# Decoder with two attentions and two routed layers: masks, keys and values in two row groups

## The edit

The mask matmul contracts over 64 rows instead of 128: one bank uses rows 0 to 63, the other rows 64 to 127, with weights `twice` (two stacked identities, side by side). The first attention's values are computed once for each tile of 128 tokens into one bank, and VectorE copies them, by sequence and head parity, into both halves of `v_x`, whose other entries are cleared once at the start. The context is transposed two tiles at a time, so that even tiles lie on rows 0 to 63 and odd tiles on rows 64 to 127; keys and values are computed from each half with its own copy of the weights, the keys and values of even tiles in one bank, those of odd tiles in the other. The order of steps is the same.

```diff
 # constants
+"twice": f((p % S)[:, None] == (p % S)[None, :])
 # banks taken
-"att_v": 2
+"att_v": 1
 # GpSimd, at the start
+            pool.memset(v_x, 0.0).then_inc(cleared, 1)
 # ScalarE
                 elif kind == "ctx_l":
-                    act.activation(ctxT[:], bank(u)[0:CD], ACT.Copy)...
+                    act.activation(ctxT[:], bank(u)[:, 0:2 * P], ACT.Copy)...
                 elif kind == "ctx_kv":
-                    full(u)
-                    act.activation(xkT[:], bank(u), ACT.Identity, bias=b_xk[:, 0:1])...
-                    full(u + 1)
-                    act.activation(xv[:, :, 0:D], tiles(bank(u + 1)), ACT.Copy)...
+                    for h in range(2):
+                        full(u + h)
+                        act.activation(xkT[:].rearrange("p (i h q) -> p h i q", i=2, h=2)[:, h],
+                                       bank(u + h)[:, 0:2 * P].rearrange("p (i q) -> p i q", i=2), ACT.Identity, bias=b_xk[:, 0:1])
+                        act.activation(xv[:].rearrange("p (i h) d -> p h i d", h=2)[:, h, :, 0:D],
+                                       bank(u + h)[:, 2 * P:4 * P].rearrange("p (i d) -> p i d", i=2), ACT.Copy)...
 # VectorE
                 elif kind == "att_v":
-                    for half in range(2):
-                        v = full(u + half)
-                        for i in range(4):
-                            ins = dve.tensor_tensor(v_x[:, 4 * half + i], tiles(v[:, i * D:(i + 1) * D]), tiles(vmask),
-                                                    ALU.mult)
-                        ins.then_inc(light_done[bank_of[u + half]], 1)
+                    v = full(u).rearrange("p (b t c) -> p b t c", b=TILES, t=TILES)
+                    v_seqs = v_x.rearrange("p (b s) t c -> p s b t c", s=2)
+                    for s in range(2):
+                        for a in range(2):
+                            heads = slice(a * 2 * HD, (a + 1) * 2 * HD)
+                            ins = dve.tensor_copy(v_seqs[a * S:(a + 1) * S, s, :, :, heads],
+                                                  v[s * S:(s + 1) * S, :, :, heads])
+                    ins.then_inc(light_done[bank_of[u]], 1)
 # TensorE
                 elif kind == "att_v":
-                        for i in range(4):
-                            seq = 4 * half + i
-                            for a in range(2):
-                                ins = pe.matmul(bank[a * S:(a + 1) * S, i * D:(i + 1) * D], xT_in[:, seq * S:(seq + 1) * S],
-                                                w_attn[:, 2 * D:3 * D], start=True, stop=True)
+                    for i in range(TILES):
+                        ins = pe.matmul(bank[:, i * D:(i + 1) * D], xT_in[:, i * P:(i + 1) * P], w_attn[:, 2 * D:3 * D],
+                                        start=True, stop=True)
                 elif kind == "ctx_l":
-                    for i in range(TILES):
-                        ins = pe.transpose(bank[0:CD, i * P:(i + 1) * P], ctx_l[:, i], ident)
+                    for i in range(2):
+                        ins = pe.transpose(bank[:, i * P:(i + 1) * P], ctx_l[:, 2 * i:2 * i + 2].rearrange("p t c -> p (t c)"),
+                                           ident)
                 elif kind == "ctx_kv":
-                    pe.matmul(bank, w_xk, ctxT[:], start=True, stop=True)...
-                    bank = take(u + 1)
-                    for i in range(TILES):
-                        ins = pe.matmul(bank[:, i * D:(i + 1) * D], ctxT[:, i * P:(i + 1) * P], w_xv, start=True, stop=True)
+                    for h, bank in enumerate(halves):
+                        pe.matmul(bank[:, 0:2 * P], w_xk[S * h:S * h + S], ctxT[S * h:S * h + S], start=True, stop=True)
+                    for i in range(2):
+                        for h, bank in enumerate(halves):
+                            ins = pe.matmul(bank[:, (2 + i) * D:(3 + i) * D], ctxT[S * h:S * h + S, i * P:(i + 1) * P],
+                                            w_xv[S * h:S * h + S], start=True, stop=True)
                 elif kind == "att_scores":
-                    for bank in halves:
-                        pe.matmul(bank, identb, causal, start=True, stop=False)
+                    for h, bank in enumerate(halves):
+                        heads = slice(S * h, S * h + S)
+                        pe.matmul(bank, twice[heads], causal[heads], start=True, stop=False)
```

More of the change, by code:

```diff
@@ L50 @@
             ("b_attn", P, 3), ("w_proj", P, D), ("b_proj", 1, D)]
-FFN_PACK = [("w_xk", CD, D), ("b_xk", P, 1), ("w_xv", CD, D), ("w_xq", P, D), ("b_xq", P, 1), ("b_xv", P, D),
+FFN_PACK = [("w_xk", P, D), ("b_xk", P, 1), ("w_xv", P, D), ("w_xq", P, D), ("b_xq", P, 1), ("b_xv", P, D),
             ("edges", P, 32), ("before", P, E * E)] + [
     x for st in (3, 6) for x in ((f"w_gate{st}", P, E), (f"b_gate{st}", P, E))]
-MASK_PACK = [("identb", P, P), ("causal", P, PAIRS * S), ("earlier", P, P), ("every", P, P)]
+MASK_PACK = [("identb", P, P), ("twice", P, P), ("causal", P, PAIRS * S), ("earlier", P, P), ("every", P, P)]
 def width(columns):
@@ L227, in merged_work @@
     return out
-LIGHT_USES = {"att_in": 1, "att_k": 1, "att_q": 1, "att_v": 2, "ctx_in": 1, "ctx_l": 1, "ctx_kv": 2, "att_scores": 2,
+LIGHT_USES = {"att_in": 1, "att_k": 1, "att_q": 1, "att_v": 1, "ctx_in": 1, "ctx_l": 1, "ctx_kv": 2, "att_scores": 2,
               "att_turn": 1, "att_values": 1, "att_out": 1, "ln_turn": 1, "router": 1, "route": 1, "rows_turn": 1,
@@ L327, in decoder @@
         w_xq, b_xq, w_xk, b_xk, w_xv, b_xv = (small[k] for k in ("w_xq", "b_xq", "w_xk", "b_xk", "w_xv", "b_xv"))
-        identb, causal, earlier, every = (small[k] for k in ("identb", "causal", "earlier", "every"))
+        identb, twice, causal, earlier, every = (small[k] for k in ("identb", "twice", "causal", "earlier", "every"))
         w_gate, b_gate = ({st: small[f"{k}{st}"] for st in (3, 6)} for k in ("w_gate", "b_gate"))
@@ L389, in decoder @@
         headsT = sb("headsT", [P, 2, SEQS, S])
-        ctxT = sb("ctxT", [CD, G])
+        ctxT = sb("ctxT", [P, 2 * P])
         gate_src = sb("gate_src", [P, TILES, 2, S])
@@ L749, in _ @@
                     full(u)
-                    act.activation(ctxT[:], bank(u)[0:CD], ACT.Copy).then_inc(light_done[bank_of[u]], 1)
+                    act.activation(ctxT[:], bank(u)[:, 0:2 * P], ACT.Copy).then_inc(light_done[bank_of[u]], 1)
                 elif kind == "ctx_kv":
                     k = g % 2
-                    full(u)
-                    act.activation(xkT[:], bank(u), ACT.Identity, bias=b_xk[:, 0:1]).then_inc(light_done[bank_of[u]], 1)
-                    full(u + 1)
                     if g == 0:
                         act.wait_ge(cleared, 3)
-                    act.activation(xv[:, :, 0:D], tiles(bank(u + 1)), ACT.Copy).then_inc(light_done[bank_of[u + 1]], 1)
+                    for h in range(2):
[3 more added lines that the diff above has]
+                        act.activation(xv[:].rearrange("p (i h) d -> p h i d", h=2)[:, h, :, 0:D],
+                                       bank(u + h)[:, 2 * P:4 * P].rearrange("p (i d) -> p i d", i=2),
+                                       ACT.Copy).then_inc(light_done[bank_of[u + h]], 1)
                 elif kind == "att_shift":
@@ L849, in _ @@
             dve.tensor_copy(mask_pack[:], mask_f32).then_inc(masks_done, 1)
-            dve.wait_ge(cleared, 3 + len(taken_e))
+            dve.wait_ge(cleared, 4 + len(taken_e))
             dve.wait_ge(small_in, 16)
@@ L1138, in _ @@
                 elif kind == "att_v":
[L1139 to L1142, removed]
-                        for i in range(4):
-                            seq = 4 * half + i
-                            for a in range(2):
-                                ins = pe.matmul(bank[a * S:(a + 1) * S, i * D:(i + 1) * D], xT_in[:, seq * S:(seq + 1) * S],
-                                                w_attn[:, 2 * D:3 * D], start=True, stop=True)
-                        ins.then_inc(light_full[bank_of[u + half]], 1)
+                    bank = take(u)
+                    read_out(("att_in", g))
+                    for i in range(TILES):
+                        ins = pe.matmul(bank[:, i * D:(i + 1) * D], xT_in[:, i * P:(i + 1) * P], w_attn[:, 2 * D:3 * D],
+                                        start=True, stop=True)
+                    ins.then_inc(light_full[bank_of[u]], 1)
                 elif kind == "ctx_in":
@@ L1162, in _ @@
                     pe.wait_ge(small_in, 16)
-                    for i in range(TILES):
-                        ins = pe.transpose(bank[0:CD, i * P:(i + 1) * P], ctx_l[:, i], ident)
+                    for i in range(2):
+                        ins = pe.transpose(bank[:, i * P:(i + 1) * P], ctx_l[:, 2 * i:2 * i + 2].rearrange("p t c -> p (t c)"),
+                                           ident)
                     ins.then_inc(light_full[bank_of[u]], 1)
                 elif kind == "ctx_kv":
```

(23 more changed lines are left out.)

## What the kernel has to compute

```python
def _L0_attn_ref(x, W_attn, b_attn, W_proj, b_proj):      # 16 heads of 8 channels, causal
    q, k, v = jnp.split(x @ W_attn + b_attn, 3, axis=-1)
    ...
    att = jnp.einsum('bhqd,bhkd->bhqk', q, k) * (1.0 / jnp.sqrt(jnp.float32(hd)))
    att = jax.nn.softmax(jnp.where(causal, att, -jnp.inf), axis=-1)
    y = jnp.einsum('bhqk,bhkd->bhqd', att, v)
    ...
def _L1_xattn_ref(query, key, value, Wq, bq, Wk, bk, Wv, bv):   # one head, 64-channel context
    q = query @ Wq + bq; k = key @ Wk + bk; v = value @ Wv + bv
    attn = jax.nn.softmax(jnp.einsum('bqe,bke->bqk', q, k), axis=-1)
    return jnp.einsum('bqk,bke->bqe', attn, v)

x = _layernorm(x + _L0_attn_ref(x, ...))
x = _layernorm(x + _L0_xattn_ref(x, ctx_512, tok, ...))    # all 8 experts for every token
x = _layernorm(x + _L0_ffn_ref(x, ...))                    # top 2 of 8 experts
x = _layernorm(x + _L1_attn_ref(x))                        # mean over earlier tokens
x = _layernorm(x + _L1_xattn_ref(x, ctx_512, ctx_512, ...))
x = _layernorm(x + _L1_ffn_ref(x, ...))                    # top 2 of 8 experts
```

## Where the time went without the edit

| | before |
|---|---|
| median of 3 runs | 824.86 us (820.14 to 825.03) |
| profiled execution | 828.64 us, span 826.8 us |
| TensorE matmul (PE) busy | 717.3 us, 87% |
| VectorE (DVE) busy | 529.9 us, 64% |
| ScalarE (ACT) busy | 481.4 us, 58% |
| GpSimd (POOL) busy | 377.0 us, 46% |
| chain that ended last | PE 75%, DVE 11%, ACT 7%, issue 3%, POOL 2% |
| line 1179 (score masks), PE | 64 instructions, 19.3 us busy |
| line 1146 (first values), PE | 256 instructions, 16.2 us busy |
| line 892 (first values), DVE | 64 instructions, 13.5 us busy |
| line 1164 (context transposes), PE | 32 instructions, 5.3 us busy |
| line 1169 (second keys), PE | 16 instructions, 12.4 us busy |
| line 1172 (second values), PE | 64 instructions, 11.9 us busy |

### Profiler output for the unedited kernel

How to read it: one execution, slowest core, us unless ns; L and a number is a source line. 1 busy time by engine, 2 the same in 40 slices (tenths; PEclk the granted TensorE clock), 3 DMA queues, 4 the chain that set the end, 5 groups by cost and what they waited for, 6 DMA issues and landing times.

```text
span 826.8 us, 18466 instructions
## 1 busy us (share of the span) xinstructions
PE 717.3 (87%) x6064; PEld 608.9 (74%) x6064; DVE 529.9 (64%) x2091; ACT 481.4 (58%) x1215; POOL 377.0 (46%) x425
## 2 busy tenths in 40 slices
PE   5779999999999999958799999789999899978820
PEld 3456888878788899845587888578998689868820
DVE  3777776888987785698678688564624386305304
ACT  3546565575656565446577656458756688636522
POOL 1816000516527450577770067763177652553343
PEclk9999999999999999987899999769999799979975
DMA  9920000000002244212233222846787557767421
GB/s 295 310 54 2 2 1 2 13 2 14 14 2 78 64 117 110 61 33 71 81 94 91 65 56 61 278 122 188 205 227 217 148 163 203 209 176 204 128 60 51
DMA packets 113260, 88.34 MB, mean 107 GB/s; under 512 B 21392, under 2 KB 96912, under 8 KB 112912
## 3 DMA queue, kind: packets, MB, share of 16 engines
q1 hardware_dynamic: 102176, 66.43, 29.2%
q0 software_dynamic: 8192, 16.79, 6.9%
q10 hardware_dynamic: 2800, 3.94, 1.5%
HBM read 59.93 MB, written 27.20 MB: 105 GB/s over the span
## 4 chain that ended last, share of the span: by engine, by line
PE 75%; DVE 11%; ACT 7%; issue 3%; POOL 2%; DMA 1%; ACTq 1%; DVEq 0%; POOLq 0%; SPq 0%
PE mix L1256 13%; PE hid L1280 11%; PE mix L1301 10%; PE light L1186 4%; PE hid L1238 4%; PE light L1208 4%; PE hid L1239 3%; PE hid L1240 3%; ACT x_all L788 3%; PE light L1195 3%; PE light L1265 2%; PE light L1218 2%; PE light L1226 2%; PE light L1136 2%; PE light L1179 2%
## 5 line engine op out<-in xcount | busy, mean ns | idle before, releaser
L684 POOL DMA_INDIRECT rows_back<-rows_done,slot x128 | 121.7, 950 | 136.0 <-issue 61.3
L669 POOL DMA_INDIRECT rows_sorted<-x_all,slot x128 | 124.9, 976 | 87.9 <-DVE slot L1056 50.3
L1256 PE MATMUL mix<-late 128*128 128x128 f32 x1024 | 124.9, 276 | 0.3 <-DVE z L986 0.3
L1256 PEld LDWEIGHTS mix<-late 128*128 128x128 f32 x1024 | 121.0, 192 | 4.9 <-issue 2.4
L822 ACT ACTIVATE hidden_s<-hid,early 128x128 f32<-128x128 f32 x340 | 96.5, 370 | 45.9 <-PE hid L1280 45.7
L1008 DVE TENSOR_TENSOR rows_y<-mix,b_out 128x128 f32<-128x128 f32 x170 | 43.7, 288 | 118.0 <-PE mix L1301 107.5
L808 ACT ACTIVATE late<-hid 128x512 f32<-128x512 f32 x128 | 75.0, 596 | 54.9 <-PE hid L1240 48.9
L1280 PE MATMUL hid<-rowsT,early 128*128 128x128 f32 x680 | 95.7, 287 | 11.0 <-ACT rowsT L828 11.0
L1280 PEld LDWEIGHTS hid<-rowsT,early 128*128 128x128 f32 x680 | 87.0, 200 | 16.5 <-ACT rowsT L828 15.9
L1301 PE MATMUL mix<-late,hidden_s 128*128 x680 | 92.0, 280 | 2.2 <-ACT hidden_s L822 1.0
L1301 PEld LDWEIGHTS mix<-late,hidden_s 128*128 128x128 f32 x680 | 84.4, 195 | 3.6 <-issue 3.4
(11 more groups left out here) (147 smaller groups left out, 1369.8 us busy)
## 6 DMA issues: line engine op xcount, KB each, us to landing
early<-in_w_in SPq DMA_DIRECT2D x85, 258.0 KB, 3.3
rows<-rows_sorted SPq DMA_DIRECT2D x38, 256.0 KB, 3.1
rows_done<-rows_y SPq DMA_DIRECT2D x38, 256.0 KB, 2.6
staged<-in_w_in SPq DMA_DIRECT2D x85, 64.5 KB
rows_sorted<-rows SPq DMA_DIRECT2D x2, 1984.0 KB, 13.5
x_all<-in_x SPq DMA_DIRECT2D x8, 256.0 KB, 8.8
rows_sorted<-x_all,slot POOLq DMA_INDIRECT x128
rows_back<-rows_done,slot POOLq DMA_INDIRECT x128
```

The costliest lines, as they stand in the source:

```text
L669: pool.indirect_dma_start(out=rows_sorted[p], out_offset=bass.IndirectOffsetOnAxis(slot[p, st][:, TILES * k + i, c:c + 1], 0), in_=x_all[: ...
L684: pool.indirect_dma_start(out=rows_back[n % 2][:, c, i], out_offset=None, in_=rows_done[p], in_offset=bass.IndirectOffsetOnAxis(slot[p, st ...
L1256: ins = pe.matmul(mix[:, m % 2, i * D:(i + 1) * D], hidden[:, k % 2, c, i * P:(i + 1) * P], w_out[2][:, e, c], start=(c == 0), stop=(c == ...
```

## Measured

The kernel now needs 3.3% less time.

The changed kernel took 795.2 us (median of 4 runs, 793.35 to 802.12) beside 824.94 us for the kernel before: a ratio of 0.9673, 95% interval 0.9625 to 0.9722. Measured again later, it took 798.95 us (6 runs) beside 825.54 us, ratio 0.9682 (0.9626 to 0.9739). So the change is worth 27 to 30 us. I had forecast 810 us, 15 us less than before, with a range from 799 to 820.

A forecast was written before the change was run, and what follows sets the result against it. TensorE was taken to bound the first attention's stages. Of 27 us off TensorE, 14 us (masks, first values) and 3 us (second attention) were counted, less about 2 us of waits: 825 - 15 = 810 us, range 799 to 820.

The forecast's parts named there:

- my 27: Whole kernel: 27 us off TensorE from the masks, the first attention's values and the second attention's keys and values.
- the masks: First attention's score masks: a pair falls from 0.54 to about 0.28 us, 0.26 us x 32 = 8 us.
- the second attention: Its keys and values: overlapped in two row groups, about 11 us over eight groups; a quarter to a half counted, 3 us.
- The first attention's values: TensorE: 8 full-height instructions take 0.90 us instead of 1.90 for 32; 1.0 us x 8 groups = 8 us.
- The discount for a fixed order: Whole kernel: about 2 us of the gain go to waits of the unchanged order of steps.
- my share: First attention: masks and values, 8 us each, counted almost whole at 14 us.
- my risk: Emptier TensorE waits for VectorE's score work; 20 us more work at the lower clock cancels the gain: 830 us.

## Review

### Why the direction was right and the size was half

The main cause of the outcome: TensorE set the pace almost everywhere that the change acts in the first attention, and the row groups took more time off it than I counted. The steps of the two traces, priced at the clock that they ran at before, give 12 us for the masks with their scores, 9 us for the first attention's values, 0.85 us x 4 + 1.7 us x 4 = 10 us for the second attention's keys and values, and about 2 us for its transposes (5.3 us busy before, 3.4 after): 33 us where I had counted 27. The time fell by 27 to 30 us. Some 3 to 4 us of that went with a higher granted clock (below), so about 23 to 25 us, roughly three quarters of the 33, can be put down to the removed work itself; in the first 350 us, where the clock was equal, 13.0 us of 17.1 us of removed TensorE time came off, 76%, and with the masks alone changed all of it (9.7 us removed, 10.6 us shorter). I had taken 15 us off the end, 56% of my 27.

Two terms of my sum failed, both too small: the masks, counted at 8 us and worth 12 us on TensorE and 14 us (9 to 18) in the kernel's time when they alone were changed; and the second attention, of whose 11 us I counted 3, and which was worth some 10 us on top of the masks and 4 us as the last part added. A third was put at nothing: a clock that moves the good way, at 3 to 4 us.

**The masks: right mechanism, term too small.** I took a mask pair from 0.54 to 0.28 us and left the scores behind it alone, 8 us in all. The pair fell to 0.32 us, and the eight score instructions from 1.06 to 0.86. With the masks alone changed, those two figures stood in the trace and the kernel took 14 us less; with the full-height masks put back into the changed kernel the scores went back to 1.06 us. A full-height matmul ahead of matmuls in two row groups thus costs 0.20 us in this stream beyond its own length. The starts of the single instructions show where: about 0.10 us between the masks and the first score, and another 0.10 us in the first pair of scores, after which all run alike. I had read the 1.06 us as a plain rate of 0.13 us for each instruction; without the switch it is 0.11 us. The Trainium skill, page "TensorEngine Tiling (Array Packing)", section "Key Properties", states that a change of the tiling mode drains TensorE: "Mode switching requires drain". This case's traces agree in that each change of the matmuls' shape around the masks has a price, and the change in part only moved it. In about half of the 32 steps the matmul ahead of the masks is a full-height one of 128 columns. There the masks start 0.21 us behind it after the change and 0.11 us before it (0.33 and 0.24 us behind a longer matmul), with the masks alone changed too, and the step gains 0.33 us instead of 0.42. That makes 12 us and not the 13.4 of 0.42 us x 32. None of the runs shows a drain by itself.

**The first attention's values: right.** I counted 8 us for one full-height pass instead of two half-width ones. It took TensorE's line from 16.2 to 8.6 us, and some 9 us with the shorter steps before and behind it (1.15 us a group, counted from start to start), since the change of shape between 64 and 128 columns is gone too. VectorE's four copies of 0.42 us took 13.5 us in all, like the eight products. On top of the masks the part was worth some 8 us; as the last one added, with the old form put back into the changed kernel, only some 2 us, neither figure surer than 4 or 5 us. The trace shows what took the rest. From the end of one output projection to the first matmul that needs the router's choice the chain took 7.77 us before, all on TensorE. With the old values and the other two parts changed it took 7.45 us, on TensorE still. With everything changed it took 7.11 us, and now the path runs through VectorE's norm, value copies and routing, while TensorE waits 0.9 us of it.

**The second attention's keys and values: right size on TensorE, too little of it counted.** I said 11 us and took 3, since TensorE has gaps around it. But a gap elsewhere in the stretch says nothing of this step: the chain of waits ran through the keys and values themselves, 3.78 us of it in a single group, and ScalarE waited for them. On top of the masks this part was worth about 10 us; put back into the otherwise changed kernel it cost 4, near my 3. How much of the 10 is removed work and how much the clock, which rose in this half of the kernel, stays open. That the gain is overlap, and not shorter instructions alone, was shown by running the two row groups one after the other: 1.65 us a group instead of 1.14, with the same instructions. The kernel's time rose by only 1 us with it, which its interval doesn't tell from nothing.

**The discount for a fixed order: real, and larger than mine.** I took 2 us for it, beside the part of the second attention that I left out. Parts that were worth 14, 10 and 8 us when added early made 26 us together, and the chain shows a reason: VectorE's share went from 11% to 18%, with a run of VectorE's norm, value copies and routing between 223 and 230 us where TensorE had been without a gap. At an equal clock some 8 to 10 us of the 33 did not come off. For the first attention my share was about right: 14 us of 16, less the 2, is three quarters, and three quarters came off in the first 350 us; it was the removed work that I had too small.

**The clock moved the other way than my risk had it.** I feared that an emptier TensorE would sit at the lower of its two clocks for longer. Over the second half its granted clock was 0.91 before and 0.94 in two profiles of the changed kernel. Over 49 runs of all kernels, compared within each kernel, 0.01 more mean clock went with about 6 us less time; the changed kernel had 0.940 in its second set of runs against 0.934 for the kernel before beside it, which would be some 3 to 4 us of the 27. That is a correlation: no run held the clock fixed, and whether shorter waits on the keys and values kept it up stays open. With the masks alone changed the mean was 0.936, and the profile's second half had less time at the lower clock too.

### What to carry to other kernels

When a matmul changes how the array is split, price its neighbours on both sides: a time above the plain rate behind it (1.06 us for work that takes 0.86 us) may belong to the switch, and part of it (0.10 us here) can come back ahead of it. Read a step's price from several of its places, since one and the same mask pair took 0.54 or 0.45 us by what stood ahead. When TensorE holds the chain through the very steps that shrink, count the removed time nearly whole for the first part, whatever gaps the surrounding stretch has; keep the discount for the later ones, and find it by adding up the next engine's own path between two points of the chain (7.1 us here, under TensorE's 7.8), which the shrinking can't go below. And price a part both ways, alone and put back: here the three parts summed to 32 us early and 15 late, and the whole was 26.

### What the runs showed that I had not expected

The switch from a full-height bf16 mask to f32 scores in two row groups cost 0.20 us in each of 32 steps, and in about half of them 0.10 us of it came back ahead of the masks when they took the scores' shape. Two row groups overlap by neighbourhood: in turn, 1.14 us a group; one group after the other, 1.65 us, since the border between them still overlapped; one row group only, 1.98 us. The mean granted clock varied between 0.927 and 0.945 over runs of these kernels, and with it the time of the kernel before from 829.75 us at 0.928 to 818.25 at 0.941.
